# Cross-attention and quantised feed-forward: weights parked in fp32 and halved during the projection of the gates

### Which function is being tuned?

```python
def lpbq_dequant(w):                      # blocks of 32, 4 bits
    s = max(max(abs(wb)) / 7, 1e-12)
    return clip(round(wb / s), -8, 7) * s
def act_qdq(x):                           # 16 bits, one scale for all of x
    scale = max(max(abs(x)) / 32767, 1e-12)
    return clip(round(x / scale), -32768, 32767) * scale
def ffn(x):
    x = act_qdq(x)
    up = act_qdq(x @ lpbq_dequant(w_up).T)
    gate = act_qdq(x @ lpbq_dequant(w_gate).T)
    gate = act_qdq(gate * fixed_qdq_u16(sigmoid(gate)))
    return act_qdq(gate * up) @ lpbq_dequant(w_down).T
x = x + xattn(layernorm(x), ctx, ctx)     # causal, D = exp(log_D - max_log_D)
x = x + ffn(layernorm(x))
```

### What does the change do?

Groups 0 to 2 (gate) are handled as before. The scaled fp32 values of groups 3 to 8 are put in two areas that are used later: up in the upper half of wg_area, down in the memory of wu_parts. ScalarE copies groups 3 to 6, VectorE groups 7 and 8, from PSUM banks 3 to 7 and 0. The transposition of group 3 moves ahead of that of the running maximum. The halvings of groups 6, 7, 8, 3, 4, 5 stand in chunks 1 to 6 of VectorE's loop over the projection of the gates, which is now written out. The projection of the gates waits for the three gate groups only, that of up for all nine.

```diff
--- before.py
+++ after.py
@@ -104,6 +104,13 @@
         wg_parts = wg_area[:, 0:2 * KT * FF].rearrange("p (i k f) -> p i k f", i=2, k=KT)
         wu_parts = sb("wu_parts", [P, 2, KT, FF], F16)
         wd_parts = sb("wd_parts", [P, 2, FT, HID], F16)
+
+
+        up_waiting = wg_area[:, 2 * KT * FF:4 * KT * FF].bitcast(F32)
+        down_waiting = wu_parts[:, :, :, :].rearrange("p i k f -> p (i k f)").bitcast(F32)
+
+        def waiting(r):
+            return (up_waiting, down_waiting)[r // 6][:, (r % 3) * CH:(r % 3 + 1) * CH]
         gates = sb("gates", [P, HALVES, BATCH, GC])
         turn_scaled = sb("turn_scaled", [P, HID])
         ident = sb("ident", [P, P])
@@ -202,6 +209,8 @@
         w_fac = sem("w_fac")
         w_tr = sem("w_tr")
         w_sc = sem("w_sc")
+        w_kept = sem("w_kept")
+        w_kept_dve = sem("w_kept_dve")
         w_hi = sem("w_hi")
         w_parts = sem("w_parts")
         stats_raw = sem("stats_raw")
@@ -349,6 +358,10 @@
             if not isinstance(b, int) or b - lag >= first:
                 lagging(part, lag, b, u)
 
+        def w_home(r):
+
+            return r % 2 if r < 3 else r if r < 8 else 0
+
         def place(h):
 
             return (h % 2) * 2 + h // 2
@@ -703,6 +716,10 @@
                     act.wait_ge(w_parts, r - 1)
                 act.activation(w_tmp[r % 2], bank[r % 2][:, :], ACT.Copy, scale=col(WMUL)).then_inc(w_sc, 1)
 
+            def keep_weights(r):
+                act.wait_ge(w_tr, r + 1)
+                act.activation(waiting(r), bank[r][:, :], ACT.Copy, scale=col(WMUL)).then_inc(w_kept, 1)
+
 
             act.wait_ge(w_fac, 1)
             scale_weights(0)
@@ -713,10 +730,11 @@
             evac_scores(BATCH - 1)
             for r in range(1, 3):
                 scale_weights(r)
+            keep_weights(3)
             act.wait_ge(m_add, 1)
             act.activation(floor_nat[:, :, :], eneg.rearrange("p s b h -> p s (b h)"), ACT.Exp, scale=-1.0).then_inc(m_floor, 1)
-            for r in range(3, 9):
-                scale_weights(r)
+            for r in range(4, 7):
+                keep_weights(r)
 
             def a_col(half, n, h):
                 return a_nat[:, half, n * NH + h:n * NH + h + 1] if isinstance(n, int) else \
@@ -733,6 +751,8 @@
                 if due(n - 1):
                     act.wait_ge(pv_done, n - 1)
                     apart(act, n - 1)
+                if isinstance(n, int) and n == 1:
+                    act.wait_ge(w_tr, 9)
                 for h in range(NH):
                     last = act.activation(decay[s][:, place(h) * SEQ:(place(h) + 1) * SEQ], max_bc[s][:, h, :], ACT.Exp,
                                           bias=a_col(0, n, h), scale=-1.0)
@@ -956,15 +976,22 @@
                     last.then_inc(scores_ready, 1)
 
             def transpose_weights(r):
-                if due(r - 1):
-                    pe.wait_ge(w_sc, r - 1)
+                if r == 2:
+                    pe.wait_ge(w_sc, 1)
+                elif r == 3:
+                    pe.wait_ge(scores_evac, 2 * BATCH)
+                elif r == 7:
+                    pe.wait_ge(m_add, 1)
+                elif r == 8:
+                    pe.wait_ge(w_sc, 3)
+                home = w_home(r)
                 for i in range(2):
                     for j in range(2):
                         if r < 6:
                             src = w_nat[:, ((r // 3) * 6 + 2 * (r % 3) + j) * HID + i * P:][:, 0:P]
                         else:
                             src = w_nat[:, 12 * HID + j * FF + (2 * (r - 6) + i) * P:][:, 0:P]
-                        last = pe.transpose(bank[r % 2][:, (2 * i + j) * P:(2 * i + j + 1) * P], src, ident[:, :])
+                        last = pe.transpose(bank[home][:, (2 * i + j) * P:(2 * i + j + 1) * P], src, ident[:, :])
                 last.then_inc(w_tr, 1)
 
             transposes(0, 0)
@@ -999,11 +1026,12 @@
             for half in range(HALVES):
                 last = pe.transpose(bank[2][0:C, half * P:(half + 1) * P], a_nat[:, half, :], ident[:, :])
             last.then_inc(m_at, 1)
+            transpose_weights(3)
             pe.wait_ge(m_scan, 1)
             for half in range(HALVES):
                 last = pe.transpose(bank[7][:, half * C:(half + 1) * C], run_max[:, half * P:(half + 1) * P], ident[0:C, 0:C])
             last.then_inc(m_mt, 1)
-            for r in range(3, 9):
+            for r in range(4, 9):
                 transpose_weights(r)
 
             def weighted_sum(n, v):
@@ -1079,7 +1107,7 @@
             gate_of = project(wg_parts, g_psum, g_evac)
             up_of = project(wu_parts, u_psum, u_evac)
             spread_column(1, red_x, 1, all_x)
-            pe.wait_ge(w_parts, 9)
+            pe.wait_ge(w_parts, 3)
             pe.wait_ge(xnt_ready, BATCH)
             pe.wait_ge(xq_ready, 1)
             gate_of(0)
@@ -1087,6 +1115,7 @@
                 pe.wait_ge(xq_ready, c + 1)
                 gate_of(c)
             pe.wait_ge(g_evac, CHUNKS * FP - 2)
+            pe.wait_ge(w_parts, 9)
             up_of(0, range(1))
             pe.wait_ge(g_evac, CHUNKS * FP)
             spread_column(2, red_g, 1, all_g)
@@ -1233,17 +1262,22 @@
             dve.tensor_scalar(col(WMUL), col(CO), W_UNIT, None, ALU.mult)
             dve.tensor_scalar(col(WFAC), col(WP2), 1.0 / W_UNIT, None, ALU.mult).then_inc(w_fac, 1)
 
-            def split_weights(r):
-                dve.wait_ge(w_sc, r + 1)
-                t4 = w_tmp[r % 2].rearrange("p (i n) -> p i n", i=2)
+            def split_weights(r, nth):
+                if r < 3:
+                    dve.wait_ge(w_sc, r + 1)
+                t4 = (w_tmp[r % 2] if r < 3 else waiting(r)).rearrange("p (i n) -> p i n", i=2)
                 if r < 6:
                     w = (wg_parts, wu_parts)[r // 3]
                     hi, lo = (w[:, i, :, 2 * (r % 3) * P:(2 * (r % 3) + 2) * P] for i in range(2))
                 else:
                     hi, lo = (wd_parts[:, i, 2 * (r - 6):2 * (r - 6) + 2, :] for i in range(2))
                 dve.tensor_copy(hi, t4).then_inc(w_hi, 1)
-                dve.wait_ge(w_hi, r + 1)
+                dve.wait_ge(w_hi, nth + 1)
                 dve.tensor_tensor(lo, t4, hi, ALU.subtract).then_inc(w_parts, 1)
+
+            def keep_weights(r):
+                dve.wait_ge(w_tr, r + 1)
+                dve.tensor_scalar(waiting(r), bank[w_home(r)][:, :], col(WMUL), None, ALU.mult).then_inc(w_kept_dve, 1)
 
 
             dve.wait_ge(gates_evac, GROUPS)
@@ -1253,7 +1287,7 @@
             dve.scalar_tensor_tensor(fabs, fz, -1.0, fz, ALU.mult, ALU.max).then_inc(m_softplus_step, 1)
             dve.tensor_tensor(csum, gates[:, :, :, 0:NH], bias_bc(0), ALU.add).then_inc(m_ib, 1)
 
-            split_weights(0)
+            split_weights(0, 0)
             dve.wait_ge(m_ln, 1)
 
             flat = lambda t: t.rearrange("p s b h -> p (s b h)")
@@ -1267,11 +1301,12 @@
             dve.tensor_tensor_scan(run_max[:, :], bank[2][0:BATCH * NH, 0:SEQ],
                                    sc[0:BATCH * NH, LOWEST:LOWEST + 1].broadcast_to([BATCH * NH, SEQ]), -3.0e38,
                                    ALU.max, ALU.max).then_inc(m_scan, 1)
-            split_weights(1)
+            split_weights(1, 1)
             dve.wait_ge(m_mt, 1)
             dve.tensor_tensor(flat(eneg), flat(eneg), bank[7][:, 0:P], ALU.add).then_inc(m_add, 1)
-            for r in range(2, 9):
-                split_weights(r)
+            split_weights(2, 2)
+            for r in range(7, 9):
+                keep_weights(r)
 
 
 
@@ -1446,9 +1481,16 @@
                 dve.tensor_reduce(dst, slot_pair(slot, j), AX.X, ALU.max, apply_absolute_value=True).then_inc(umax_done, 1)
 
             max_g = max_proj(g_evac, gmax, lambda c: c, gmax_done)
+            LATE = [6, 7, 8, 3, 4, 5]
             split_x(0)
-            with dve.Fori(1, CHUNKS) as c:
+            dve.wait_ge(w_kept, 4)
+            dve.wait_ge(w_kept_dve, 2)
+            for c in range(1, CHUNKS):
                 split_x(c)
+                if c == 4:
+                    dve.wait_ge(w_parts, 6)
+                if c <= 6:
+                    split_weights(LATE[c - 1], c + 2)
                 max_g(c - 1)
             max_g(CHUNKS - 1)
             dve.wait_ge(gmax_done, CHUNKS * FP)
```

### Where does the old version spend its time?

How to read it: one execution, slowest core, us unless ns; L and a number is a source line. 1 busy time by engine, 2 the same in 40 slices (tenths; PEclk the granted TensorE clock), 3 DMA queues, 4 the chain that set the end, 5 groups by cost and what they waited for, 6 DMA issues and landing times.

```text
span 476.3 us, 7462 instructions
## 1 busy us (share of the span) xinstructions
PE 324.7 (68%) x2236; PEld 213.1 (45%) x2236; DVE 366.0 (77%) x660; ACT 312.1 (66%) x461; POOL 210.8 (44%) x191
## 2 busy tenths in 40 slices
PE   2987965665676673599999999999000000799996
PEld 1766644554465452244444433333000000688886
DVE  5999676789999998345665499999969888665652
ACT  2676657788778765345554699999579995634310
POOL 5777540696766664000000177777748773000000
PEclk9999996999888988599999999999655555799999
DMA  8860051544433402000000033500606001143432
GB/s 321 336 263 0 2 176 54 173 166 147 177 130 135 165 11 89 0 1 0 0 0 0 0 133 139 219 38 0 265 0 237 28 0 38 52 139 128 146 119 88
DMA packets 13319, 49.00 MB, mean 103 GB/s; under 512 B 1584, under 2 KB 3312, under 8 KB 11760
## 3 DMA queue, kind: packets, MB, share of 16 engines
q1 hardware_dynamic: 13296, 48.73, 27.6%
HBM read 33.98 MB, written 14.75 MB: 102 GB/s over the span
## 4 chain that ended last, share of the span: by engine, by line
PE 32%; DVE 26%; ACT 15%; issue 13%; POOL 5%; DMA 5%; DVEq 1%; SPq 1%; ACTq 0%; POOLq 0%
PE psum L1074 15%; PE psum L1107 14%; POOL head_gain L596 5%; ACT arena L842 5%; DMA arena<-x 5%; ACT arena L868 4%; DVE umax L1446 4%; DVE gsmax L1471 3%; DVE arena L1297 3%; DVE sumsq L1302 2%; DVE wg_area L1476 2%; ACT arena L847 2%; DVE xmax L1351 2%; ACT wg_area L854 1%; DVE arena L1317 1%
## 5 line engine op out<-in xcount | busy, mean ns | idle before, releaser
L633 POOL TENSOR_TENSOR arena<-arena,wg_area 128x1024 int32 x24 | 56.8, 2367 | 101.3 <-DVE wg_area L1476 101.3
L1074 PE MATMUL psum<-arena,wu_parts 128*128 (+1 forms) x288 | 65.9, 380 | 4.3 <-ACT arena L839 3.5
L1107 PE MATMUL psum<-wd_parts,arena 128*128 128x256 f16 x576 | 64.9, 277 | 4.4 <-DVE arena L1589 4.4
L1074 PE MATMUL psum<-arena,wg_area 128*128 (+1 forms) x288 | 65.1, 391 | 3.3 <-DVE arena L1431 3.3
L1107 PEld LDWEIGHTS psum<-wd_parts,arena 128*128 128x128 f16 x576 | 57.2, 99 | 12.2 <-issue 4.7
L1439 DVE TENSOR_REDUCE gmax<-arena (+1 forms) x24 | 29.3, 1220 | 28.5 <-ACT arena L826 28.5
L905 PE MATMUL psum<-ident,red 128*128 128x128 f32 x6 | 2.5, 409 | 70.5 <-DVE red L1409 54.0
L826 ACT ACTIVATE arena<-psum 128x1024 f32 (+1 forms) x24 | 24.6, 1024 | 34.2 <-PE psum L1074 34.2
L1074 PEld LDWEIGHTS psum<-arena,wg_area 128*128 128x128 f16 x288 | 28.8, 100 | 39.5 <-issue 7.3
L1074 PEld LDWEIGHTS psum<-arena,wu_parts 128*128 128x128 f16 x288 | 27.0, 98 | 42.6 <-ACT arena L839 9.2
L893 ACT ACTIVATE arena<-arena,sc 128x1536 int16<-128x1536 int32 x15 | 22.9, 1570 | 32.9 <-DVE arena L1589 27.1
(11 more groups left out here) (154 smaller groups left out, 769.3 us busy)
## 6 DMA issues: line engine op xcount, KB each, us to landing
arena<-running_max SPq DMA_DIRECT2D x16, 512.0 KB, 3.7
up_spill<-arena SPq DMA_DIRECT2D x4, 1536.0 KB, 5.1
arena<-up_spill SPq DMA_DIRECT2D x4, 1536.0 KB, 6.8
arena<-x SPq DMA_DIRECT2D x8, 512.0 KB, 6.2
arena<-ctx_t SPq DMA_DIRECT2D x4, 1024.0 KB, 7.3
arena<-ctx_nat SPq DMA_DIRECT2D x16, 256.0 KB, 4.1
x_spill<-arena SPq DMA_DIRECT2D x8, 512.0 KB, 2.7
arena<-x_spill SPq DMA_DIRECT2D x8, 512.0 KB, 4.2
```

Of the source, the lines that this page charges most:

```text
L633: pool.tensor_tensor(int_pair(c, j), int_pair(c, j), sigq[j], ALU.mult).then_inc(gs_ready, 1)
L1074: last = pe.matmul(bank[ft][:, :], parts[:, wp, k, ft * P:(ft + 1) * P], chunk_xq(c, xp, k), start=(n == 0 and k == 0), stop=(n == 2 and k ...
L1107: last = pe.matmul(bank[t][:, 0:HID], o_parts[v][:, o:o + P], wd_parts[:, wp, k, :], start=(q == 0 and k == 0), stop=(q == 2 and k == FT - 1))
```

### How long did it take before?

| | |
|---|---|
| time before, median of 3 | 479.22 us (475.97 to 481.19) |
| profiled execution, its own time | 478.0 us |
| its span | 476.3 us |
| granted TensorE clock, mean | 0.878 of full |
| busy: PE, DVE, ACT, POOL | 324.7, 366.0, 312.1, 210.8 us |

### What was predicted before the run?

The prediction took the weights' stretch ahead of attention, where ScalarE and VectorE wait for each other, to be on the path; 479.2 - 2.9 for earlier decays, with the halvings free later, gave 476.3 us, range 473.0 to 479.6.

### Did it help?

Change in run time: -0.43%.

| | before | after |
|---|---|---|
| time, median of 20 runs | 479.31 us (475.91 to 481.19) | 476.91 us (474.64 to 478.74) |
| ratio | | 0.9957, 95% interval 0.9938 to 0.9975 |
| profiled execution, its own time | 478.0 us | 476.73 us |

The kernel became faster by 0.43%, about 2.1 us (1.2 to 3.0 by the interval); the medians stand 2.4 us apart. The two profiled executions stand only 1.3 us apart.

The account below looks back on a forecast made before the run.

Parts of the forecast that it names:

- The next wait: Ahead of attention: the load of the running maxima ends last, at about 71.1 us, so the decays start 2.9 us earlier.
- The halvings in the gate projection: Projection of the gates: 1.11 us in each of six chunks fits VectorE's idle gaps under TensorE's 7.77 us period; price nothing.
- The gain carried through attention unchanged: Attention: it follows as a chain, so the 2.9 us of the earlier decays is carried to its end.
- The feared other side: Attention: the shifted start aligns VectorE and GpSimd worse, 0.4 us per batch over sixteen, 6.4 us in all, ending near 482.7 us.

### Why was the prediction right, and where one step of it missed?

**Main cause.** The time fell by 0.43% (479.31 to 476.91 us in the medians; by the ratio 2.1 us, 1.2 to 3.0) because six halvings of 1.11 us left VectorE's work ahead of attention, so that attention begins earlier (its first decays at 71.44 and not 73.95 us); the projection of the gates takes the halvings in at no price that shows. With the six halvings alone put back ahead of attention the kernel took 480.03 us, 1.001 of the time before (0.9988 to 1.0033), and VectorE reached its first product of scores and decays at 76.46 us instead of 73.18 us.

**The next wait: right, with the load put too short.** The forecast was that the decays would start at 71.1 us, held up by the load of the running maxima, and not at the 69.0 us at which ScalarE would be free. ScalarE was free at 68.48 us, VectorE at 70.13 us (forecast 70.2), and the decays started at 71.44 us after 2.96 us of waiting for the load. Executions begin their transpositions of the weights at slightly different times, so the gain is best counted from there: the decays start 15.28 us behind it in three traces of the kernel before and 12.99 and 13.02 us behind it in two of the kernel after. That is 2.3 us, not 2.9. The term that was put too small is the load: about 4.2 us from issue to the decays (67.20 to 71.44 us), where 3.7 had been put.

**The halvings in the gate projection: right.** They were forecast to cost nothing. VectorE's first maximum of a chunk slid, the third waited 1.37 us as before, and TensorE's period stayed at 7.77 us.

**The gain carried through attention unchanged: this step left out the clock.** The chain itself does carry: from TensorE's second weighted sum (the matmuls of values and decayed scores) to the gate projection it takes 114.50 us before and 114.46 us after. What has no term in the forecast is TensorE's clock in the first two batches, where TensorE's steps follow one another and their length counts in full. TensorE idles ahead of its first weighted sum (4.58 us before, 7.30 us after), and in both kernels its granted clock is at 0.50, 1.2 GHz, when it starts again; the weighted sum takes 2.83 us in both. In the first pair of traces the clock was back at about 80.5 us before and 82.6 us after, though the work began 2.5 us earlier. So the first turn back (16 matmuls that bring the result back to one row per position) ran at half clock in the kernel after only: from its start to the second weighted sum it took 3.74 instead of 1.98 us, and 0.78 us of 2.50 reached the gate projection. That pair understates the change. Another execution of the kernel before, of 480.55 us, showed the same long turn back and a second weighted sum of 2.25 instead of 1.52 us, and its gate projection started 2.5 us later than in the execution of 478.0 us. Both traces of the kernel after had the long turn back; two of three of the kernel before did not.

By the Trainium skill, "TensorE: Matmul & The Clock Gate", Part 1, one kernel has a different number of slow matmuls from run to run, because the gate's own timing runs free of the kernel's start. On the variation these traces agree: the matmuls of the first turn back of the unchanged kernel before took 2.2 us (1.16 + 1.05) in two traces and 4.0 us (2.10 + 1.91) in one. Its reason no run here tests.

**What the shift itself is worth.** With TensorE kept at work in its waits by transpositions that feed nothing, in both kernels, the clock stayed at 1.00 from 64 to 88 us, and the change was worth 2.25 us at the start of the gate projection and 2.19 us in the time (475.78 to 473.59 us). The measured 2.1 us (1.2 to 3.0) is the same size. So the sum of 476.3 us came out within 0.6 us of 476.91 us not because the clock does not matter, but because it matters alike in both kernels: it takes 4.0 us from the kernel before and 3.8 us from the kernel after in the median (479.75 to 475.78 us, 477.36 to 473.59 us), while in a single execution it moves by 2.5 us. The forecast had no term for it and gave no reason that it would cancel; that it did was luck.

**Left open.** How often either kernel has the short and the long turn back: three traces of the kernel before show that both exist. What sets the moment at which the clock comes back. That the load of the maxima is all that holds the decays back at 71.4 us is read from the wait; no run made the load faster.

**The feared other side did not come.** VectorE and GpSimd keep their order in attention: first products of a batch come every 7.0 us in both kernels from the seventh batch on (108.48, 115.49 before; 107.77, 114.78 after).

### What carries over to other kernels?

Work that feeds only a late stage can be parked unfinished and completed in a stage whose engine waits anyway, but count the gain only up to the next wait, here a load issued at 67.2 us. Where TensorE idles just ahead of a chain of its own steps, look at the clock at which that chain starts, in the kernel before as well as after: here it was the half clock in both, and the toll (3.8 to 4.0 us) cancelled. One trace of each kernel can mis-size a change of 0.5%: here a pair showed 0.8 us at the gate projection, and holding the clock in both kernels showed 2.25 us. Count times of two traces from a common step ahead of the change; here that step lay up to 0.7 us apart (58.14 to 58.81 us).

### What did the runs show of the hardware?

56 fp32 transpositions of 128x128 that nobody reads, in a wait of 7.3 us, kept the granted clock at 1.00 and made the kernel 3.8 us faster in the median (477.36 to 473.59 us); they took 6.28 us, and the first weighted sum behind them started no later (75.13 and 75.19 us). 65 of them, spread over the waits of the kernel before, brought more (4.0 us) than the change itself (2.1 us). The spread of the runs was smaller as well: 1.9 and 1.8 us over 6 runs of each kernel with its waits filled, 3.7 us over 10 runs of the kernel after and over 23 of the kernel before on the same chip. Six runs are few, so how much of this is the clock is open.
